# A graph network's first stage: fills from the beginning, weight loads last, q stored between the fills

**Profiler page.** How to read it: one execution, slowest core, us unless ns; L and a number is a source line. 1 busy time by engine, 2 the same in 40 slices (tenths; PEclk the granted TensorE clock), 3 DMA queues, 4 the chain that set the end, 5 groups by cost and what they waited for, 6 DMA issues and landing times. The chain is left out here.

```text
span 3465.0 us, 84184 instructions
## 1 busy us (share of the span) xinstructions
PE 3122.7 (90%) x23119; PEld 2870.2 (83%) x23119; DVE 2761.0 (80%) x4972; ACT 1982.4 (57%) x4762; POOL 2198.0 (63%) x1997
## 2 busy tenths in 40 slices
PE   2199999999999942999999999999999999999964
PEld 1188888888888831999999999999999999999953
DVE  5366666666666653999999999999999999999953
ACT  1033333333333331888888888888888888888830
POOL 3577777777777655566666666666666666666530
PEclk8599999999999955999999999999999999999975
DMA  8599999999999962777777777777777777777731
GB/s 300 162 272 280 279 278 281 279 278 282 279 277 281 269 183 78 203 212 211 210 210 210 210 210 210 211 211 211 211 210 209 211 211 211 210 210 211 213 93 37
DMA packets 807556, 763.44 MB, mean 220 GB/s; under 512 B 399264, under 2 KB 668031, under 8 KB 806733
## 3 DMA queue, kind: packets, MB, share of 16 engines
q1 hardware_dynamic: 630826, 641.34, 61.6%
q0 software_dynamic: 56640, 87.65, 11.0%
q10 hardware_dynamic: 120030, 33.79, 4.5%
HBM read 471.62 MB, written 291.76 MB: 220 GB/s over the span
## 5 line engine op out<-in xcount | busy, mean ns | idle before, releaser
L1511 POOL DMA_INDIRECT xg<-h_tab,src_i x792 | 947.4, 1196 | 219.0 <-issue 185.2
L809 POOL DMA_INDIRECT kv<-kv_tab,src_i x808 | 799.8, 990 | 246.1 <-issue 245.5
L1571 PE MATMUL bank<-C_hi,z_hi 128*128 128x256 f32 x4040 | 658.4, 293 | 0.0
L1571 PE MATMUL bank<-C_lo,z_hi 128*128 128x256 f32 x4040 | 604.1, 279 | 0.0
L1521 POOL TENSOR_TENSOR kq<-kvs,q_of 128x512 f32<-128x512 f32 x202 | 259.0, 1282 | 540.1 <-DVE kvs L1747 540.1
L1571 PEld LDWEIGHTS bank<-C_hi,z_hi 128*128 128x128 f32 x4040 | 531.8, 189 | 0.7
L1571 PEld LDWEIGHTS bank<-C_lo,z_hi 128*128 128x128 f32 x4040 | 530.9, 188 | 0.0
L933 DVE TENSOR_TENSOR wsb<-bank,b 128x512 f32<-128x512 f32 x404 | 279.1, 691 | 298.2 <-PE bank L997 298.0
L1726 DVE TENSOR_TENSOR z_lo<-z,z_hi 128x1024 fp32r<-128x1024 f32 x404 | 493.0, 1220 | 20.4 <-ACT z_hi L1623 3.3
L1571 PE MATMUL bank<-C_hi,z_lo 128*128 128x256 f32 x3232 | 508.8, 279 | 0.0
L1623 ACT ACTIVATE z_hi<-z 128x1024 fp32r<-128x1024 f32 x404 | 426.3, 1055 | 142.4 <-PE bank L1571 139.0
(11 more groups left out here) (258 smaller groups left out, 5200.7 us busy)
## 6 DMA issues: line engine op xcount, KB each, us to landing
w_tab<-wsb SPq DMA_DIRECT2D x202, 512.0 KB, 3.5
sh<-sh_tab SPq DMA_DIRECT2D x404, 256.0 KB
win<-w_tab SPq DMA_DIRECT2D x202, 512.0 KB, 4.7
sum_edge<-rowt SPq DMA_DIRECT2D x202, 288.0 KB, 3.9
q_edge<-zq SPq DMA_DIRECT2D x202, 256.0 KB
qs<-q_edge SPq DMA_DIRECT2D x202, 256.0 KB, 4.1
sum_edge<-rows ACTq DMA_DIRECT2D x202, 136.0 KB
qs<-q_edge SPq DMA_DIRECT2D x202, 128.0 KB
```

Of the source, the lines that this page charges most:

```text
L809: pool.indirect_dma_start(kv[b][:, q, :], None, kv0_tab, bass.IndirectOffsetOnAxis(ap=src_i[:, i * Q + q:i * Q + q + 1], axis=0))\
L1511: pool.indirect_dma_start(xg[b][:, q, :], None, h1_tab, bass.IndirectOffsetOnAxis(ap=src_i[:, i * Q + q:i * Q + q + 1], axis=0))\
L1571: ins = nc.tensor.matmul(bank[6 + q // 2][:, (q % 2) * 2 * O1:(q % 2 + 1) * 2 * O1], zt[b % 2][:, c, e], ct[:, c, :], start=(n == 0), stop ...
```

**Starting point.**

| | before |
|---|---|
| time, median of 3 (lowest to highest) | 3468.43 us (3467.76 to 3470.05) |
| profiled execution: time / span | 3466.76 / 3465.0 us |
| PE, DVE, ACT, POOL busy | 3122.7, 2761.0, 1982.4, 2198.0 us |
| first stage: us from the start, DMA share, GB/s | 0 to 39: 0.63, 220; 39 to 45: 0.50, 146; 45 to 105: 1.02, 397; 105 to 158: 0.26, 65 |
| VectorE's wait for the gathered rows | 15.06 us, until 97.47 us |
| GpSimd's wait for the store of q | 18.26 us, until 108.99 us |

**Task.**

```python
h = relu(layernorm(x))                       # 3125 x 64
q, k, v = h @ Wq + bq, h @ Wk + bk, h @ Wv + bv
score = exp(clip(sum(k[src] * q[dst], per head) / 8, -5, 5))
wv = segment_sum(v[src] * score, dst)        # and z = segment_sum(score, dst)
x = x + ...                                  # output layer and layer norm
h = relu(layernorm(x))
# second layer: attention with tensor products of h[dst], edge_attr_9 and an MLP of edge_attr_64,
# softmax over the edges of a node, segment_sum, output layer, batch norm
```

**Change tried.**

- The 32 fills: three are issued as soon as the zeros are set, five more in the first block once the lists of neighbours are in (six before), 24 in the third block.
- The weight loads that the first stage's projections do not need move from ScalarE in the first block to SyncE behind the last fill.
- q and kv are stored by SyncE between the fills (behind fills 18 and 20) instead of by ScalarE.
- dst's rows are turned and their last elements taken before src's rows are turned; the relu moves from VectorE to ScalarE; VectorE waits for four copies instead of six.
- Tiles are gathered in groups of two instead of five, and the counts inside the tiles begin once 16 of 26 have come.
- The edge rows of the first stage (qfirst), the third (qf) and the last rows (lrows, in both layers) go in two transfers instead of seven.
- The first stage's semaphores are freed after the second stage, with that stage's.

```diff
-            n_groups = [(0, 2)] + [(a, min(a + 5, NJ + 1)) for a in range(2, NJ + 1, 5)]
+            n_groups = [(a, a + 2) for a in range(0, NJ + 1, 2)]
+            AT_ONCE, EARLY_FILLS, Q0_AT, KV0_AT, GOT_A = 3, 8, 18, 20, 16
...
+                    sp.wait_ge(pad_set, 1)
+                    for k in range(AT_ONCE):
+                        sp.dma_start(*fills[k]).then_inc(filled[k % 4], 16)
                     sp.wait_ge(near_in, 32)
-                    for k in range(6):
+                    for k in range(AT_ONCE, EARLY_FILLS):
                         need(sp, filled[k % 4], 16 * (k // 4))
                         sp.dma_start(*fills[k]).then_inc(filled[k % 4], 16)
...
                     roots(act, st, var1, std1, 1)
-                    for a, b in loads:
-                        act.dma_start(a, b).then_inc(W_SEM, 16)
...
                     sp.wait_ge(rows_in, 64)
-                    for k in range(6, len(fills)):
+                    for k in range(EARLY_FILLS, len(fills)):
                         sp.wait_ge(filled[k % 4], 16 * (k // 4))
                         sp.dma_start(*fills[k]).then_inc(filled[k % 4], 16)
+                        if k == Q0_AT:
+                            sp.wait_ge(proj_out, len(pj_groups))
+                            for a, b in even(0, NP):
+                                sp.dma_start(q0_tab[0:N, :].rearrange("(p j) d -> p j d", j=NJ)[a:b],
+                                             kvq[a:b, :, 2 * D:3 * D]).then_inc(q0_put, 16)
+                        if k == KV0_AT:
+                            for a, b in even(0, NP):
+                                sp.dma_start(kv0_tab.rearrange("(p j) d -> p j d", j=NJ)[a:b], kvq[a:b, :, 0:2 * D])\
+                                  .then_inc(tabs, 16)
+                    for a, b in loads:
+                        sp.dma_start(a, b).then_inc(W_SEM, 16)
                     sp.wait_ge(tabs, 48)
...
-                    for g in range(7):
-                        n = P if g < 6 else NTR - 6 * P
-                        sp.dma_start(rows_of[g * P:g * P + n, 0, :], qfirst[0:n, g, :]).then_inc(first_put, 16)
-                    sp.wait_ge(first_put, 16 * 7)
+                    sp.dma_start(rows_of[0:6 * P, 0, :].rearrange("(g t) d -> t g d", g=6), qfirst[:, 0:6, :])\
+                      .then_inc(first_put, 16)
+                    sp.dma_start(rows_of[6 * P:NTR, 0, :], qfirst[0:NTR - 6 * P, 6, :]).then_inc(first_put, 16)
+                    sp.wait_ge(first_put, 32)
...
-                    dve.wait_ge(tpose_out, 6)
+                    dve.wait_ge(tpose_out, 4)
...
-                    dve.wait_ge(tiles_got, 16 * (NJ + 1))
                     for j in range(NJ + 1):
+                        if j == 0:
+                            dve.wait_ge(tiles_got_a, 16 * GOT_A)
+                        if j == GOT_A:
+                            dve.wait_ge(tiles_got_b, 16 * (NJ + 1 - GOT_A))
...
-        nc.clear_and_free_semaphores(edge_sems)
+        nc.clear_and_free_semaphores(edge_sems + first_sems)
```

More of the change, by code:

```diff
@@ L253, in gnn @@
             into = tsb("into", [1, 3, NTR])
[L255 to L267, removed]
+            first_sems = []
@@ new lines, in first_sem @@
+            def first_sem(name):
+                first_sems.append(nc.alloc_semaphore(name=name))
+                return first_sems[-1]
+            x_in, lin, rows_in, pad_set, zero_set = first_sem("x_in"), first_sem("lin"), first_sem("rows_in"), first_sem("pad_set"), first_sem("zero_set")
+            consts, poolc, dstep, rows_cast = first_sem("consts"), first_sem("poolc"), first_sem("dstep1"), first_sem("rows_cast")
+            tpose, tpose_out, last_mm = first_sem("tpose"), first_sem("tpose_out"), first_sem("last_mm")
@@ new lines, in gnn @@
+            var1, std1, h_ready, w2z = first_sem("var1"), first_sem("std1"), first_sem("h_ready"), first_sem("w2z")
+            hT_mm, hT_out, proj_mm, proj_out, tabs = (first_sem("hT_mm"), first_sem("hT_out"), first_sem("proj_mm"),
+                                                      first_sem("proj_out"), first_sem("tabs"))
+            filled = [first_sem(f"filled{k}") for k in range(4)]
+            tiles_ready, start_ready = first_sem("tiles_ready"), first_sem("start_ready")
+            tiles_got_a, tiles_got_b = first_sem("tiles_got_a"), first_sem("tiles_got_b")
@@ new lines, in gnn @@
+            q0_put = first_sem("q0_put")
+            q_scat, first_set, first_got, first_put = first_sem("q_scat"), first_sem("first_set"), first_sem("first_got"), first_sem("first_put")
+            w0_in = first_sem("w0_in")
+            into_ready, into_mm, dst16_set, dst16_out, mask_zero, mask_set, mask_out = (first_sem("into_ready"), first_sem("into_mm"), first_sem("dst16_set"), first_sem("dst16_out"), first_sem("mask_zero"),
+                                                                   first_sem("mask_set"), first_sem("mask_out"))
@@ L559, in _, with take_rows @@
                         act.dma_start(rows[0:NT - 6 * P, 6, :], tab[6 * P:NT, :]).then_inc(rows_in, 16)
-                    for n in range(2):
+                    nc.scalar.activation(cen[:, :, :], cen[:, :, :], ACT.Relu).then_inc(h_ready, 1)
+                    def take_rows(n):
                         for half in range(2):
@@ L566, in _ @@
                                                  bank[2 * n + half][:, 0:w], ACT.Copy).then_inc(tpose_out, 1)
+                    take_rows(0)
                     for half in range(2):
@@ L571, in _ @@
                                              ACT.Copy).then_inc(tpose_out, 1)
+                    take_rows(1)
                     act.dma_start(q0_tab[N:N + 1, :], zrow[0:1, 0, :]).then_inc(q0_put, 16)
@@ L581, in _ @@
                                              bank[6 + g % 2][0:NP, 0:(b - a) * 3 * D], ACT.Copy).then_inc(proj_out, 1)
[L582 to L588, removed]
                     act.wait_ge(dst16_set, 2)
@@ L606, in _ @@
                                 tile_rows[:, j, :], None, dst_tab,
-                                bass.IndirectOffsetOnAxis(ap=tiles_i[:, j:j + 1], axis=0)).then_inc(tiles_got, 16)
+                                bass.IndirectOffsetOnAxis(ap=tiles_i[:, j:j + 1], axis=0))\
+                                .then_inc(tiles_got_a if j < GOT_A else tiles_got_b, 16)
                     pool.wait_ge(q0_put, 48)
@@ L638, in _ @@
                     dve.tensor_copy(first_i[0:NT - 6 * P, 6:7], dst_r[0:NT - 6 * P, 6, 0:1]).then_inc(first_set, 1)
-                    dve.tensor_scalar(cen[:, :, :], cen[:, :, :], 0.0, None, ALU.max).then_inc(h_ready, 1)
-                    dve.wait_ge(tpose_out, 6)
+                    dve.wait_ge(tpose_out, 4)
                     dve.wait_ge(consts, 4)
@@ L701, in _, with turn_rows @@
                     pe.wait_ge(consts, 4)
-                    for n in range(2):
+                    def turn_rows(n):
                         pe.wait_ge(rows_cast, 2 * n + 2)
@@ L711, in _ @@
                                 ins.then_inc(tpose, 1)
+                    turn_rows(0)
                     for half in range(2):
@@ L717, in _ @@
                                          start=True, stop=True).then_inc(last_mm, 1)
+                    turn_rows(1)
                     pe.wait_ge(h_ready, 1)
@@ L1015, in load_last_rows @@
             of_tile = sum_edge.rearrange("(t p) f -> t p f", p=P)
-            for g, (a, b) in enumerate(c_groups):
-                sp.dma_start(lrows[0:b - a, g, :], of_tile[a:b, P - 1, :]).then_inc(got, 16)
+            sp.dma_start(lrows[:, 0:6, :], of_tile[0:6 * P, P - 1, :].rearrange("(g t) f -> t g f", g=6)).then_inc(got, 16)
+            sp.dma_start(lrows[0:NTR - 6 * P, 6, :], of_tile[6 * P:NTR, P - 1, :]).then_inc(got, 16)
         def feature_parts(F):
@@ L1024, in transpose_last_rows @@
         def transpose_last_rows(pe, lrows, F, got, done):
-            pe.wait_ge(got, 16 * len(c_groups))
+            pe.wait_ge(got, 32)
             for k, (f0, f1) in enumerate(feature_parts(F)):
@@ L1189, in _ @@
                     rows_of = q1_edge.rearrange("(t p) d -> t p d", p=P)
-                    for g, (a, b) in enumerate(c_groups):
-                        sp.dma_start(rows_of[a:b, 0, :], qf[0:b - a, g, :]).then_inc(qf_put, 16)
-                    sp.wait_ge(qf_put, 16 * 7)
+                    sp.dma_start(rows_of[0:6 * P, 0, :].rearrange("(g t) d -> t g d", g=6), qf[:, 0:6, :])\
+                      .then_inc(qf_put, 16)
+                    sp.dma_start(rows_of[6 * P:NTR, 0, :], qf[0:NTR - 6 * P, 6, :]).then_inc(qf_put, 16)
+                    sp.wait_ge(qf_put, 32)
                     sp.wait_ge(tab3, 32 * NG)
```

**Outcome.** Change in run time: -0.44%.

The changed kernel takes 3452.93 us (median of 4 runs, 3450.54 to 3454.90) against 3468.52 us for the kernel before (4 runs, 3467.76 to 3470.05): 15.6 us less, ratio 0.9956, 95% interval 0.9940 to 0.9972. The forecast was 3438 us. The profiled execution after took 3453.49 us, its span 3451.8 us.

The account below looks back on a forecast made before the run. The prediction took GpSimd's chain of gathers, scatters and stores, held late by q's store and the fills, to bound the first stage. Sum: 3468 - 27 (earlier scatters) - 2 - 1 (fewer stores) = 3438 us; 8 times in 10, 3429 to 3449.

Parts of the forecast that it names:

- the early end of the first block: First stage: without ScalarE's weight loads the first block ends near 24 us, bringing the edge rows in 12 us earlier.
- The edge rows at 32 us: End of the first block: the edge rows are in at about 32 us instead of 44.56 us.
- The fills done 60 us after the rows, at 397 GB/s: First stage: 24 fills, q, kv and gathered rows take 60 us, ending near 92 us; scatters start 27 us earlier.
- Two stores instead of seven: 2 us, and 1 us in later stages: Behind the first stage's scatters, fewer stores give 2 us; the same edit in later stages perhaps 1 us.
- The way to a slower kernel: First stage: q's store blocks SyncE's queue 33.73 us, stopping the fills; scatters near 126 us, kernel 3474 us; slower: chance 0.03.
- q's values were ready: First stage: q's values come at about 55 us, 22 us after the rows; its store lands before GpSimd asks.
- hid under scatters: First stage: the weight loads, issued after the fills in about 19 us, hide under the 32 us of scatters.

**Why the prediction was half right.**

The main cause of the measured outcome, 15.6 us less, is the early end of the first block. Taking the weight loads out of it let ScalarE ask for the edge rows at 27.03 us instead of 39.16 us. With the loads alone put back into that block the kernel took 3462.19 us against 3466.43 us before on the same chip: the second stage began 11.86 us later than in the changed kernel, out of 15.53 us gained there; 1.91 us of the 11.86 are because the loads ended even later than before. The forecast had this mechanism; its sum was nearly twice the gain, 30 us against 15.6. It missed in three sizes: the scatters began 12.6 us later than forecast (104.60 us against 92), 3.25 us of them from the edge rows and 9.35 us from the fills, and storing in fewer transfers behind them gave 0.6 us instead of 3.

**The edge rows at 32 us.** The forecast had the lists of dst and src loaded by 32 us. The first block ended as forecast: VectorE was done at 24.27 us (24 forecast). But the rows then took 8.22 us to come in (27.03 to 35.25 us) instead of 5.40 us (39.16 to 44.56 us before). Five fills had been issued shortly before, the last at 22.3 us, and it took 9.3 us to land. With the weight loads back in the block the rows were asked for only at 41.07 us, after those fills, and took 5.58 us. So the term was mis-sized, by 3.25 us.

**The fills done 60 us after the rows, at 397 GB/s.** This is the step that failed: the forecast moved the stores of q and kv into the fills' own queue and still priced them, by their bytes, at the rate of a stretch without them in that queue. The bytes were nearly as forecast, 24.50 MB from 35 to 104 us against 23.9; the rate was not. It averaged 355 GB/s. It fell to 277 GB/s from 56 to 68 us, while q was stored between the fills, and to 298 GB/s from 72 to 82 us, while kv was, with the DMA engines taken throughout; against 397 GB/s these two windows are 2.4 MB short, or 6.1 us, by estimate. In the last 2.6 us before the scatters, while the last fill landed, it was 83 GB/s. The 397 GB/s of the kernel before were read where q's store ran beside the fills from ScalarE's queue, and kv's began, from there too, only in the last 4.4 us. With both stores put back on ScalarE's queue, the changed kernel moved 391 to 404 GB/s from 56 to 82 us and its last fill landed 57.6 us after the rows. With them between the fills the stretch took 69.35 us, and its end, the last fill, is what the scatters waited for (19.48 us at the end of GpSimd's wait).

The runs show which part of the stores the time went to. With kv alone moved behind the weight loads the stretch was 6.14 us shorter, though kv's bytes account for 4.0. With kv there and q stored in long rows in one transfer of 128 partitions, the rate stayed at 399 to 406 GB/s from 56 to 82 us, and the stretch took 59.87 us. Of that last edit, long rows with the leftover transfer of 13 partitions gave 62.82 us against 63.10 with short rows, and storing all 128 partitions at once gave the remaining 2.95 us; short rows without a leftover were not run. Row length, the time in which SyncE issues the stores (8.84 us down to 2.29) and its wait for the projections each seemed an explanation, and none of them moved the stretch by more than 2.1 us. Why 13 partitions cost so much is not shown: no row here tells single DMA engines apart. By the rule in the Trainium skill, DMA: Bandwidth & Descriptors, section "Why a DMA increments its semaphore by 16 and not by 1" (the largest number up to 16 that divides the outer size on both sides), such a copy would run on 13 of the 16 engines, an estimate. That would make the load uneven, but one row of 6.4 KB on each of 13 engines is some 0.26 us at a sixteenth of 400 GB/s, far from 2.95 us, so the measurement leaves it open.

**Two stores instead of seven: 2 us, and 1 us in later stages.** The forecast gave this to the rows stored behind the scatters in fewer transfers. From the first scatter to the second stage it is 37.37 us against 37.99: 0.6 us. In the later stages nothing of it shows: from the second stage on, the changed kernel took 3309.8 us and the kernel before 3307.5, and all eleven kernels that were profiled lie between 3306.5 and 3309.9.

Together: 9.31 us from the rows, 5.60 from a stretch of 69.35 us instead of 74.95 between the first late fill and the scatters, 0.62 behind it, 15.53 in all. The changed kernel has two late fills fewer, 24 instead of 26 (1.6 MB, 4 us at 397 GB/s by estimate); no run tests that part alone.

**What held.** q's values were ready at 56.39 us (55 forecast), and GpSimd's gathers of q rows waited for nothing. The weight loads, issued by 113.77 us, hid under scatters that ran until 136.9 us. The way to a slower kernel, q's store blocking SyncE's queue for 33.7 us, did not come: it took 8.84 us. The forecast left out the counts on VectorE, which the scatters need as well. With a copy of q behind them they were done at 87.97 us, before the scatters' 104.60, and at 110.36 us in the kernel before. Moved forward by the 9.31 us of the rows alone they would have come near 101 us, by estimate: early enough here, but too late for the kernel with q in one transfer, whose scatters begin at 95.25 us. So the faster counts look like a condition of going further; no run tests this.

**What q's place was worth.** With the stores of q and kv put back on ScalarE the second stage began at 142.06 us instead of 141.97. The fills then ended near 92.9 us, just where the forecast had them, but q landed at 94.92 us and its gathers pushed the scatters to 103.76 us. So the interleaving turned a wait for q into an equal wait for the fills. The Trainium skill, DMA: Bandwidth & Descriptors, section "Queues, rings and completion order", says that a DMA engine takes turns between the queues packet by packet. The trace fits that: q beside the fills held ScalarE's queue for 33.28 us while the total rate stayed at 391 to 404 GB/s from 56 to 82 us.

**What to carry to other kernels.**

A rate read where a small store runs beside large transfers from another queue need not hold when that store is moved into their own queue: here 391 to 404 GB/s became 277 to 392, while q's store there in long rows and without a leftover left 399 to 406. Price such a store by a stretch that has it in the same queue, or by what the large transfers behind it lose. Where two inputs of a step come from the same busy engines, bringing one forward pushes the other back, and the gain is what the later of the two gains. An issuing engine that holds up a barrier is worth looking for first: here 25 small loads at the end of a block, needed much later, were most of the gain.

**What the runs showed of the hardware.**

- The DMA engines' busy share does not tell a full rate: 0.98 and 1.00 stood beside 277 and 298 GB/s while rows of 256 and 512 bytes were stored, 1.01 beside 416 GB/s behind those stores, where nearly all that moved was fills.
- The queue of a small store matters for the large ones. q's rows of 256 bytes, issued from ScalarE's queue, held that queue for 33.28 us beside 391 to 404 GB/s in all; issued between the fills, they held SyncE's for 8.84 us, and the rate fell to 277 GB/s.
- One transfer of 128 partitions did better than 112 and 13 with the same rows of 6.4 KB: 59.87 us of fill stretch against 62.82. The 13 partitions of kv, a tenth of its bytes, cost 1.67 of its 6 us, but two kernels with the same stores differ by 1.06 us.
- Fills already issued, up to four at a time, cover an issuing engine that stands still for 6 us: the rate in those 6.1 us was 403 GB/s, and taking the wait away changed the stretch by 0.1 us.
